# First-layer normalization moved from GpSimd to VectorE, and the head stage's weight products moved from the preparation into the first layer

## What was changed

VectorE takes over `normalize_x` of the first layer from GpSimd, unchanged in its arithmetic, behind `take_edges` in each tick. The products for the heads leave the preparation: TensorE makes them in its second tick (of the first group, behind `project`), and ScalarE and VectorE keep them at the end of their first full tick. The GRU's products go to banks 2, 3, 4, 6 and 7 instead of 0 to 4. The two small products that the first layer itself needs (`W0e`, `c0`) come ahead of the GRU's. The wait for the whole preparation moves from the first transposition to the first `aggregate`; `project` of the first two groups waits for the banks that it takes over.

```diff
--- before.py
+++ after.py
@@ -160,6 +160,8 @@
         p_mm, p_hi, p_done = sem("prep_products"), sem("prep_high"), sem("prep_done")
         p_ahi = sem("prep_act_high")
         p_ce, p_b0 = sem("prep_output_bias"), sem("prep_first_bias")
+        p_rep, p_w0, p_w0c, p_w0e, p_lo = (sem("prep_bias_spread"), sem("prep_first_products"), sem("prep_first_columns"),
+                                           sem("prep_first_weights"), sem("prep_low"))
         dve_met, pool_met, sp_met = sem("vector_waits_met"), sem("gpsimd_waits_met"), sem("sync_waits_met")
 
         ln_bn, ln_mv, ln_ve = sem("ln_bn"), sem("ln_mv"), sem("ln_ve")
@@ -258,6 +260,10 @@
 
         hd_s, HTd_s = work[6], work[5]
         adjTd_s = sT[:, 0:2 * ROWS].rearrange("p (b j e) -> p b j e", b=2, j=GW)
+
+        def product_bank(l):
+
+            return (2, 3, 4, 6, 7)[l]
 
         def sm(h, k):
 
@@ -365,15 +371,6 @@
                     pool.tensor_tensor(rstd[:, b], ve[:, b], half[:, :], ALU.pow).then_inc(ln_rstd, 1)
                 return stage
 
-            def normalize_x(g, b, _):
-
-                pool.wait_ge(ln_nmr, g + 1)
-                back(pool, a_T, g - 1)
-                for j in range(GW):
-                    last = pool.tensor_scalar(h_s[:, b, j], x_all[:, g, j], rstd[:, b, j:j + 1], nmr[:, b, j:j + 1],
-                                              ALU.mult, ALU.add)
-                last.then_inc(ln_h, 1)
-
             def add_attended(g, b, _):
 
                 pool.wait_ge(a_at, g + 1)
@@ -384,7 +381,7 @@
                 pool.wait_ge(a_s3, g * 2 + 1)
                 pool.tensor_tensor(deg[:, g], deg[:, g], half[:, :], ALU.pow).then_inc(d_pow, 1)
 
-            sweep((1, [(4, ln_pow(A_PH)), (3, normalize_x), (-3, add_attended)]), (1, [(4, ln_pow(B_PH))]))
+            sweep((1, [(4, ln_pow(A_PH)), (-3, add_attended)]), (1, [(4, ln_pow(B_PH))]))
 
             def deg_pow_in_second_step(g, b, l):
                 if l == 1:
@@ -519,14 +516,22 @@
                         dve.tensor_copy(sT[:, 512 * k:512 * k + n], ps[:, k, 0:n]).then_inc(p_Tc, 1)
                 dve.wait_ge(p_Tc, TB // 2)
                 dve.wait_ge(p_TcA, TB // 2)
-                dve.tensor_copy(b0rep, r_b0.to_broadcast([P, P]))
+                dve.tensor_copy(b0rep, r_b0.to_broadcast([P, P])).then_inc(p_rep, 1)
+                dve.tensor_copy(W0e[:, 0:P], sT[:, 0:P])
+                for b in range(2):
+                    last = dve.memset(Y_s[b][:, :, P + 1:P + 2], 1.0)
+                last.then_inc(a_ycol, 1)
+                dve.wait_ge(p_w0, 1)
+                dve.tensor_copy(W0e[:, P:P + 2], ps[:, 5, 0:2])
+                dve.tensor_copy(c0[:, :], ps[:, 5, 2:4]).then_inc(p_w0c, 1)
+                dve.wait_ge(p_w0c, 1)
+                dve.tensor_tensor(c0[:, 0:1], c0[:, 0:1], ab[:, :], ALU.add).then_inc(p_w0e, 1)
                 dve.tensor_copy(fcbrep, along(r_fcb))
                 for k in range(2):
                     dve.tensor_copy(fcbkq[:, k * LOW:k * LOW + HEADS], r_fcb)
                 dve.tensor_copy(gate_b[:, 2:3], r_bih[:, 2:3])
                 dve.tensor_copy(gate_b[:, 3:4], r_bhh[:, 2:3])
                 dve.tensor_tensor(gate_b[:, 0:2], r_bih[:, 0:2], r_bhh[:, 0:2], ALU.add).then_inc(p_bld, 1)
-                dve.tensor_copy(W0e[:, 0:P], sT[:, 0:P])
                 dve.tensor_copy(W2T[:, :], sT[:, P:2 * P])
                 whhT = sT[:, T_WHH * P:(T_WHH + 3) * P]
                 dve.tensor_copy(gru_w[:, 0, STEPS], whhT).then_inc(p_hi, 1)
@@ -538,17 +543,15 @@
                     return
                 for l in range(STEPS):
                     dve.wait_ge(p_ahi, l + 1)
-                    dve.tensor_tensor(gru_w[:, 1, l], ps[:, l, 0:3 * P], gru_w[:, 0, l].bitcast(F32), ALU.subtract)
+                    dve.tensor_tensor(gru_w[:, 1, l], ps[:, product_bank(l), 0:3 * P], gru_w[:, 0, l].bitcast(F32),
+                                      ALU.subtract).then_inc(p_lo, 1)
+
+            def prepare_heads(g):
                 for k in range(2):
                     dve.wait_ge(p_ahi, STEPS + k + 1)
                     s = slice(512 * k, 512 * k + 512)
-                    dve.tensor_tensor(G[:, 1, s], ps[:, 6 + k], G[:, 0, s].bitcast(F32), ALU.subtract)
+                    dve.tensor_tensor(G[:, 1, s], ps[:, 6 + k], G[:, 0, s].bitcast(F32), ALU.subtract).then_inc(p_lo, 1)
                 dve.wait_ge(p_mm, STEPS + 3)
-                dve.wait_ge(w_small, 16 * len(W_SMALL))
-                dve.tensor_copy(W0e[:, P:P + 2], ps[:, 5, 0:2])
-                dve.tensor_copy(c0[:, :], ps[:, 5, 2:4]).then_inc(p_hi, 1)
-                dve.wait_ge(p_hi, 2)
-                dve.tensor_tensor(c0[:, 0:1], c0[:, 0:1], ab[:, :], ALU.add)
                 wqk = ps[:, 5, 8:8 + 2 * HEADS].rearrange("p (h t) -> p t h", t=2)
                 for k in range(2):
                     dve.tensor_copy(Wkq[:, k * LOW:k * LOW + HEADS], wqk[:, 1 - k])
@@ -568,11 +571,6 @@
                 dve.wait_ge(p_ce, 3)
                 dve.scalar_tensor_tensor(ce_rows[:, :], ce[:, :], ident[:, 1:2], ce_rows[:, :].bitcast(F32),
                                          ALU.mult, ALU.add).then_inc(p_ce, 1)
-
-                for b in range(2):
-                    last = dve.memset(Y_s[b][:, :, P + 1:P + 2], 1.0)
-                last.then_inc(a_ycol, 1)
-
 
             def take_edges(g, q, _):
 
@@ -593,13 +591,22 @@
                 dve.wait_ge(a_s2, g + 1)
                 dve.tensor_tensor(small[:, b, 4], small[:, b, 3], ef[:, g], ALU.mult).then_inc(a_s3, 1)
 
+            def normalize_x(g, b, _):
+
+                dve.wait_ge(ln_nmr, g + 1)
+                back(dve, a_T, g - 1)
+                for j in range(GW):
+                    last = dve.tensor_scalar(h_s[:, b, j], x_all[:, g, j], rstd[:, b, j:j + 1], nmr[:, b, j:j + 1],
+                                             ALU.mult, ALU.add)
+                last.then_inc(ln_h, 1)
+
             def keep_gT(g, q, _):
 
                 dve.wait_ge(b_g, g + 1)
                 dve.tensor_copy(gT_all[:, g], ps[:, 1]).then_inc(b_gT, 1)
 
             sweep((1, [(2, prepare), (4, by_pairs(ln_stats(A_PH, lambda g, b: dve.wait_ge(x_ld[b], (g - b) * 8 + 16)))),
-                            (-2, by_pairs(finish)), (3, by_pairs(ln_shift(A_PH))), (0, take_edges), (2, prepare_more)]),
+                            (-2, by_pairs(finish)), (3, by_pairs(ln_shift(A_PH))), (0, take_edges), (3, by_pairs(normalize_x)), (2, prepare_more), (0, by_pairs(once(prepare_heads)))]),
                   (1, [(4, by_pairs(ln_stats(B_PH, lambda g, b: dve.wait_ge(a_x1, g + 1)))),
                        (3, by_pairs(ln_shift(B_PH))), (1, keep_gT)]), ring=4)
 
@@ -815,7 +822,9 @@
                     act.activation(sT[:, 512 * k:512 * k + n], ps[:, k, 0:n], ACT.Copy).then_inc(p_TcA, 1)
                 for l in range(STEPS):
                     act.wait_ge(p_mm, l + 1)
-                    act.activation(gru_w[:, 0, l], ps[:, l, 0:3 * P], ACT.Copy).then_inc(p_ahi, 1)
+                    act.activation(gru_w[:, 0, l], ps[:, product_bank(l), 0:3 * P], ACT.Copy).then_inc(p_ahi, 1)
+
+            def prepare_heads(g):
                 for k in range(2):
                     act.wait_ge(p_mm, STEPS + k + 1)
                     act.activation(G[:, 0, 512 * k:512 * k + 512], ps[:, 6 + k], ACT.Copy).then_inc(p_ahi, 1)
@@ -865,7 +874,7 @@
             def aggregated(g, b, _):
                 back(act, b_g, g - 1)
 
-            sweep((1, [(2, prepare), (0, keep_adjT), (1, lambda g, b, _: keep_T(g, b, 0)), (-2, scale_attended), (0, exps)]),
+            sweep((1, [(2, prepare), (0, keep_adjT), (1, lambda g, b, _: keep_T(g, b, 0)), (-2, scale_attended), (0, exps), (0, once(prepare_heads))]),
                   (1, [(1, lambda g, b, _: keep_T(g, b, 1)), (3, aggregated), (3, ln_apply(B_PH, h_s, free_h))]))
 
 
@@ -1051,27 +1060,31 @@
             def tT(k):
                 return sT[:, k * P:(k + 1) * P]
 
+            pe.wait_ge(p_rep, 1)
+            pe.matmul(ps[:, 5, 0:2], r_w0, r_a, start=True, stop=True)
+            pe.matmul(ps[:, 5, 2:4], b0rep, r_a, start=True, stop=True).then_inc(p_w0, 1)
             for l in range(STEPS):
-                pe.matmul(ps[:, l, 0:3 * P], tT(T_GW + l), sT[:, T_WIH * P:(T_WIH + 3) * P], start=True,
+                pe.matmul(ps[:, product_bank(l), 0:3 * P], tT(T_GW + l), sT[:, T_WIH * P:(T_WIH + 3) * P], start=True,
                           stop=True).then_inc(p_mm, 1)
-            pe.wait_ge(w_fp, 16)
-            for h in range(HEADS):
-                last = pe.matmul(ps[:, 6 + h // 4, (h % 4) * P:(h % 4) * P + P], tT(T_FC + h), r_fp[:, h],
-                                 start=True, stop=True)
-                if h % 4 == 3:
-                    last.then_inc(p_mm, 1)
-            pe.wait_ge(p_bld, 1)
-            pe.matmul(ps[:, 5, 0:2], r_w0, r_a, start=True, stop=True)
-            pe.matmul(ps[:, 5, 2:4], b0rep, r_a, start=True, stop=True)
-            for h in range(HEADS):
```

(38 more changed lines are left out.)

## The program it belongs to

```python
h = jnp.maximum(_layernorm(x, axis=-1), 0.0)
x = x + _L0_gnn_ref(h, adj, ...)      # first layer
h = jnp.maximum(_layernorm(x, axis=-1), 0.0)
x = x + _L1_gnn_ref(h, adj, ...)      # second layer, GRU
...                                   # third layer, graph convolution
h = jnp.maximum(_layernorm(x, axis=-1), 0.0)
x = x + _L3_gnn_ref(h, adj, ...)      # fourth layer, heads

# _L0_gnn_ref: attention with separable logits
h = jnp.einsum('bnd,ed->bne', hidden, W_w) + W_b
e = h @ a1; f = h @ a2
u = mask * jnp.exp(e[:, :, None] + f[:, None, :] + a_b[0])
h_prime = jnp.einsum('bnm,bmd->bnd', u / jnp.sum(u, axis=2, keepdims=True), h)

# _L1_gnn_ref: per step
m = jnp.einsum('bnd,de->bne', h, weight[l])
agg = jnp.einsum('bij,bid->bjd', A, m)
h = _gru_cell(agg, h, w_ih, w_hh, b_ih, b_hh)   # weight[l] and w_ih are multiplied ahead

# _L3_gnn_ref: fc_w and fp_w are multiplied ahead, head by head, as are fc_w with q_w and k_w
feat_proj = (feats @ fc_w + fc_b).reshape(bs, n, HEADS, dim).transpose(0, 2, 1, 3)
q = feat_proj @ q_w + q_b
k = feat_proj @ k_w + k_b
out = softmax(leaky_relu(masked(q + k^T))) @ feat_proj   # then @ fp_w + fp_b + feats
```

## Where the time went without the edit

| | before |
|---|---|
| three runs, us | 950.14, 952.92, 953.38 |
| profiled execution, us | 953.6 |
| its span, us | 951.8 |
| mean granted TensorE clock | 0.983 |
| TensorE matmul busy | 885.4 us, 93% |
| VectorE busy | 741.0 us, 78% |
| ScalarE busy | 771.6 us, 81% |
| GpSimd busy | 681.2 us, 72% |

### One profiled run, no edit

How to read it: one execution, slowest core, us unless ns; L and a number is a source line. 1 busy time by engine, 2 the same in 40 slices (tenths; PEclk the granted TensorE clock), 3 DMA queues, 4 the chain that set the end, 5 groups by cost and what they waited for, 6 DMA issues and landing times.

```text
span 951.8 us, 18681 instructions
## 1 busy us (share of the span) xinstructions
PE 885.4 (93%) x5465; PEld 770.3 (81%) x5465; DVE 741.0 (78%) x2642; ACT 771.6 (81%) x1581; POOL 681.2 (72%) x624
## 2 busy tenths in 40 slices
PE   4887789999999999999999976879999999999997
PEld 3877668888888888888888866758888888888886
DVE  4676766666666666666669999988999999999885
ACT  1499987777777777777776657989999999999996
POOL 3599435656777656556557756679999999899896
PEclk9799999999999999999999988999999999999999
DMA  7241000000000000000000012110100111100100
GB/s 212 67 134 35 0 2 1 1 1 1 1 1 1 1 1 1 1 1 1 1 1 1 23 39 73 48 37 19 46 27 27 27 38 37 28 27 27 34 20 23
DMA packets 48138, 25.36 MB, mean 27 GB/s; under 512 B 2851, under 2 KB 47606, under 8 KB 48038
## 3 DMA queue, kind: packets, MB, share of 16 engines
q1 hardware_dynamic: 46768, 23.44, 8.7%
q10 hardware_dynamic: 1078, 0.53, 0.2%
q0 software_dynamic: 192, 0.20, 0.1%
HBM read 18.92 MB, written 4.19 MB: 24 GB/s over the span
## 4 chain that ended last, share of the span: by engine, by line
PE 45%; POOL 30%; issue 11%; DVE 8%; ACT 4%; DMA 1%; SPq 0%; DVEq 0%; POOLq 0%; ACTq 0%
POOL edges L430 12%; PE ps L1134 11%; PE ps L1136 11%; PE ps L1135 11%; PE ps L1187 6%; POOL gT_all L423 6%; POOL edges L423 6%; PE ps L1166 4%; POOL work L373 3%; DVE bn L460 2%; POOL rstd L365 2%; ACT work L803 1%; DMA hT_all<-in_L_gnn_fc_w 1%; DVE mv L466 1%; ACT hT_all L939 1%
## 5 line engine op out<-in xcount | busy, mean ns | idle before, releaser
L398 POOL TENSOR_TENSOR work<-hT_all,work 128x512 f32<-128x512 f32 x80 | 120.6, 1507 | 158.6 <-ACT work L904 158.6
L1134 PE MATMUL ps<-split,gru_w 128*128 128x512 f32 x480 | 195.0, 406 | 1.4 <-DVE split L612 1.4
L1136 PE MATMUL ps<-split,gru_w 128*128 128x512 f32 x480 | 188.0, 392 | 0.0
L1135 PE MATMUL ps<-split,gru_w 128*128 128x512 f32 x480 | 187.2, 390 | 0.0
L430 POOL TENSOR_TENSOR edges<-edges,small 128x512 f32<-128x512 f32 x128 | 139.2, 1088 | 0.0
L1279 PE MATMUL ps<-hT_all,edges 128*128 128x128 f32 x1024 | 135.5, 275 | 0.0
L402 POOL TENSOR_TENSOR work<-work 128x512 f32<-128x512 f32 x80 | 129.5, 1619 | 6.3
L1279 PEld LDWEIGHTS ps<-hT_all,edges 128*128 128x128 f32 x1024 | 125.6, 192 | 0.8
L635 DVE SCALAR_TENSOR_TENSOR work<-ps,gate_b,work 128x512 f32<-128x512 f32 x80 | 60.1, 751 | 73.0 <-ACT work L896 72.8
L612 DVE TENSOR_TENSOR split<-hT_all,split 128x512 fp32r<-128x512 f32 x80 | 72.6, 908 | 51.1 <-ACT split L879 51.1
L1136 PEld LDWEIGHTS ps<-split,gru_w 128*128 128x128 f32 x480 | 90.1, 188 | 20.4
(11 more groups left out here) (178 smaller groups left out, 2315.1 us busy)
## 6 DMA issues: line engine op xcount, KB each, us to landing
gT_all<-in_adj SPq DMA_DIRECT2D x32, 256.0 KB, 2.9
x_all<-in_x SPq DMA_DIRECT2D x16, 256.0 KB, 3.3
work<-in_adj SPq DMA_DIRECT2D x16, 256.0 KB, 2.8
out_x<-x_all SPq DMA_DIRECT2D x16, 256.0 KB, 2.3
gru_w<-split SPq DMA_DIRECT2D x64, 4.0 KB
gru_w<-gru_w SPq DMA_DIRECT2D x64, 4.0 KB
hT_all<-in_L_gnn_fp_w ACTq DMA_DIRECT2D x1, 512.0 KB, 8.8
hT_all<-in_L_gnn_fc_w SPq DMA_DIRECT2D x1, 512.0 KB, 9.9
```

Source lines behind the costliest of these rows:

```text
L398: pool.tensor_tensor(flat(diff[:, b]), hT_all[:, g], flat(cand_n[:, b]), ALU.subtract).then_inc(c_d, 1)
L1134: pe.matmul(ps[:, bank], hi, split[:, b, src], start=start, stop=False)
L1135: pe.matmul(ps[:, bank], lo, split[:, b, src], start=False, stop=False)
L1136: return pe.matmul(ps[:, bank], hi, split[:, b, src + 1], start=False, stop=stop)
```

## On the chip

Run time went up by 0.6%.

The changed kernel took 958.91 us (median of 7 runs, 955.86 to 960.07), the kernel before 952.98 us (7 runs beside it). The ratio is 1.006 with a 95% interval of 1.0042 to 1.0077: slower by 0.6%, where 0.7% faster was forecast.

The account below looks back on a forecast made before the run. GpSimd was taken to bound the first layer; 3.5 us from its groups plus 3.5 us from the start made 7 us, of which 6.5 were kept: 946.4 us, range 943.0 to 950.5.

Parts of the forecast that it names:

- the bound of the kernel before: First layer: GpSimd busy 9.99 of 10 us, 4.1 us a group by the sum, about 2.3 without the normalization.
- the engine that took the work over: First layer: VectorE, from 3.1 us a group, comes to 3.5 to 3.7, beside ScalarE and not clearly above it.
- the start: Preparation: TensorE's 2.9 us wait vanishes and ScalarE's first copies and exponentials run beside the products, 3 to 4 us less.
- The term that was mis-sized: First layer, VectorE: the four new normalization instructions were estimated at 0.6 us a group.
- the forecast of 3.6 us: First layer: some 10 groups take 3.6 instead of 3.95 us each, 3.5 us less.
- part of the time: First layer: part of VectorE's 3.1 us a group is time in which it shares with GpSimd; no size given.
- the second projection: Start: the second group's projection, at 39.92 us before, was expected near 36.
- The rival that was named: First layer: VectorE held at head work, then bound over 4.2 us a group; about 958 us; slower by over 0.5%: 0.10.

## Afterwards

### Why the prediction was wrong

The prediction had the bound of the kernel before right, GpSimd with 9.99 of 10 us busy in the first layer. It went wrong at the engine that took the work over, and at the start.

**Main cause.** From 48 us on, in nine ticks in a row, VectorE's normalization and GpSimd's residual sum ran at the same time, and the normalization stood still for the length of the sum. Alone the four instructions take 1.11 us a group, beside the sum 2.12. With that a tick is 4.46 us, all of it VectorE's, against 3.96 before. Two runs show it. With the normalization alone moved the kernel took 958.14 us, 1.0068 times the time before (1.0051 to 1.0084), the same loss as the full change. With only GpSimd's order changed in the full change, the sum ahead of the root, the normalization fell to 1.11 us, the tick to 3.49 us and the time to 948.32 us, 0.9961 times that before (0.9941 to 0.9981). The full change with and without that swap has the same instructions on every engine.

**The term that was mis-sized.** The prediction gave the four new instructions of a group 0.6 us on VectorE, an estimate with no row for this shape on VectorE, and put VectorE at 3.5 to 3.7 us a group. Where the two instructions don't run together that sum was a fair one, for with the sum ahead of the root a group takes 3.49 us, with ScalarE the bound at 9.90 of 10 us, and the forecast of 3.6 us was near it. The instructions themselves cost 1.11 us, almost double the estimate, but that alone would not have cost the gain. The 1.01 us of waiting did: 1.11 + 1.01 instead of 0.6. The prediction knew that the two engines held each other up for part of the time, and let that part shrink; in the kernel before it was about 0.8 us a group, and it grew.

**Why the two met every time.** GpSimd's stream has the root first and the sum behind it. The root waits for the variance, which ends VectorE's statistics in the tick, and takes 1.1 us. VectorE needs about 0.8 us for what lies between the variance and the normalization. So the root lets the sum go just after the normalization has begun: at 57.72 us against 57.46, and so in each tick that follows. The sum's input, from ScalarE's scaling in the tick before, had been there for some 3 us. In the kernel before this order did no such harm: the sum met a 128x4 product of VectorE's, 0.97 us in the mean instead of 0.16, while GpSimd itself was the bound. With the sum put ahead of the root there, it met the 128x4 variance (1.08 us instead of 0.17) and the time was unchanged, 953.42 us, ratio 0.9999 (0.9978 to 1.0019). So the swap of the sum and the root wins nothing by itself; it frees what VectorE's normalization had to win.

The Trainium skill, "SBUF — State Buffer", section "Who interferes with whom", states that VectorE and GpSimd share one pair of ports to SBUF, that a `tensor_scalar` of VectorE's in a two-port mode and an instruction of VectorE's with two SBUF inputs both need it, and that whoever issues first has the pair for the whole instruction while the other "**fully blocks** (not throttle)". Part of the trace agrees: the one instruction of the four that meets the sum lasts 1.34 us beside a sum of 1.26, the other three keep their pace, and the statistics, with one input, keep their 0.86 us beside the sum. Part of it doesn't: GpSimd's root starts at 56.73 us and lasts 1.11, and VectorE's `tensor_scalar` on 128x512 at 57.13, inside it, keeps its 0.42 us. So "for the whole instruction" holds here for the sum and not for the root. These runs show who waits and for how long. That the ports are the reason is the page's statement; no run here separates it from another kind of lock between the two engines, and no row tells in which mode a `tensor_scalar` ran.

**The start.** The prediction expected 3 to 4 us from the moved head products, because TensorE's wait of 2.9 us ahead of its first transposition goes and ScalarE can begin beside the products; it put the second projection near 36 us. It came at 37.09 instead of 39.92, but nothing of that lasted. With the head products alone moved the kernel took 952.38 us, ratio 1.0004 (0.9992 to 1.0016). The step that failed here is that it followed TensorE alone. VectorE takes part in every tick, and the last head product now ends at 36.45 us, so VectorE finishes the head work at about 38.9 and only then begins the next tick's statistics; its second `take_edges` starts at 40.41 us against 39.70 before. The moved work still stands on the path; it only has other work in front of it. To put the GRU's products ahead of the small ones as well didn't help: they ended 6.5 us earlier, but the last head product at 36.40, and the kernel took 959.05 us.

**The rival that was named.** The prediction gave its opposite, VectorE held at the head work and then the bound with over 4.2 us a group, 10% and 958 us. This happened, with 4.46 us and 958.91. It was given too small a chance: the trace before already had the sign. This is the row of a 128x4 instruction of VectorE's, from the groups by line of the kernel before, 45 to 80 us, with its mean in ns behind the busy time:

```profile
L594 DVE TENSOR_TENSOR small<-small,gT_all 128x4 f32<-128x4 f32 x9 | 8.7, 969 | 0.3
```

Its neighbours of the same size take 150 to 194 ns.

**The sum of what happened.** The GRU's first gate product starts 4.1 us later than before; the measured loss is 5.9 us. With the normalization alone moved it starts 3.7 us later. The difference, 0.8 us by the fifth group and 0.4 at the GRU, arises between 45 and 52 us: there the changed kernel's chain of waits runs over TensorE, whose granted clock was 0.72 from 40 to 50 us, and 1.00 with the normalization alone moved. In the profiled execution the rest lies mostly in one stretch at the start of the heads, where the granted clock was lower. The stretch of ten us after, and the stretch of the same times before:

```profile
644.00:654.00 10.00, 10.00 (x57) 8.82 (x56) 6.37 (x34) 7.54 (x16) 7.93 (x9) 0.78 0.12 33
```

```profile
644.00:654.00 10.00, 10.00 (x71) 8.91 (x71) 8.10 (x50) 9.05 (x19) 8.93 (x10) 1.00 0.10 27
```

A mean of 0.78 is a mix of the two levels, 2.4 and 1.2 GHz, and the chain falls back there by 1.7 us. The other traces bear it out in part. The run with the GRU's products ahead of the small ones had a clock of 0.66 from 640 to 650 us, as the changed kernel, and both end 2.4 us later in their spans than their GRU start alone would give. With the normalization alone moved the clock was 1.00 there, and it ends 0.9 us later than its GRU start would give. The two kernels with the sum ahead of the root and the normalization on VectorE end 0.8 and 1.1 us later, those with the normalization on GpSimd 0.1 and 0.7. Why the clock was lower in two of the traces no run tells, and with one trace of each kernel, beside seven executions of the kernel before that differ by 5.1 us, remainders of this size stay open.

### What to carry to other kernels

When a stage moves from GpSimd to VectorE, ask first which instruction of GpSimd's it will run beside, and look in the trace for tiny VectorE instructions with a mean near one microsecond: here they were the sign of such meetings. Then order GpSimd's stream so that a long instruction does not hang behind a wait on VectorE; here one swap of two stages was worth 1%. Work that is moved off the front of a kernel has to be followed on every engine that takes its stages in order, not only on the one that was seen waiting.

### What the hardware showed that was not expected

- A single 128x128 `tensor_scalar` of VectorE's lasts about 0.34 us alone and 1.34 us beside GpSimd's 128x512 `tensor_tensor` of 1.26 us. A 128x4 `tensor_scalar` of 0.17 us lasts 1.08 in the same place. Both end just after the sum, whatever their own size: they wait for the rest of GpSimd's instruction.
- GpSimd's root, also a `tensor_tensor` and 1.0 us long, but on 128x4, holds nobody: VectorE's 128x512 comparison keeps its 0.42 us and the normalization its 1.11 us beside it. The root itself lasts 1.01 to 1.20 us there; what makes the difference no run shows.
